# Perceiver block with routed experts: the experts' weights spread by DMA through chip memory in place of a product per pair of experts

## The chip, the cores and the metric

One core of one Trainium2 chip runs the whole kernel. The metric is the time on the device in microseconds (us). The kernel before was run three times; its median is 535.53 us.

## What is computed

The reference is one block on 256 tokens of 256 features: cross attention to a context of 4096 tokens, a causal self-attention with the difference of two softmaxes, and a mixture of experts. Each is added to the tokens and has a layer norm ahead of it. The change lies in the experts alone:

```python
probs = softmax(xf @ router_w + router_b)          # 256 tokens x 64 experts
tw, ti = top_k(probs, 8)
tw = tw / sum(tw)
for e in range(64):                                # routed experts, hidden size 64
    h = silu(xf @ w1[e] + b1[e]) @ w2[e] + b2[e]
    cw = sum(where(ti == e, tw, 0))                # weight of expert e for each token
    acc += cw[:, None] * h
shared = sum over 2 of silu(xf @ sw1 + sb1) @ sw2 + sb2     # hidden size 512 each
return x + acc + shared
```

All inputs and outputs are float32.

## The kernel before, in words

The program is written for each engine by hand, with semaphores between the engines; the order of the instructions in an engine's block is the order in which it runs them. The cross attention fills some 390 us, the self-attention runs to some 460 us, the experts from there to the end.

The experts' hidden rows are worked in 40 units of 128 rows: units 0 to 7 are the two shared experts (8 x 128 = 1024 rows), units 8 to 39 are 32 pairs of routed experts (2 x 64 rows). Each unit holds all 256 tokens as columns. Weights and tokens are split into a high and a low part in the float32r format, so that a product of full precision is a sum of three.

TensorE (the loop at L1320 to L1350) does for unit u: `hidden(u + 2)`, six products of 256 columns into one of three banks of PSUM (L1304); for a pair one more product (L1316) that spreads the weights; then the output products of unit u, which add up in `ACC` (L1348: four for a shared unit, six for a pair). So `hidden` runs two units ahead of the output. At unit 4 it transposes the routing weights (L1324), at unit 7 it adds the weighted `b2` (L1335).

The product at L1316 takes `sel`, a constant of zeros and ones that picks the two experts of pair p, and `cwT`, the transposed weights (64 experts, high and low parts on 128 partitions). It gives 128 x 256: row h holds the weight, for each token, of the expert to which hidden row h belongs. `sel` is built on POOL by four copies (L476) from `sel1`, which POOL computes at the start of the kernel (L392).

ScalarE (L677 to L690) takes SiLU of each unit from PSUM into the SBUF tile `sil` and, in the routed part, makes the high part of the `w2` of a later pair (`w2_high`, L484). POOL makes its low part (L478). VectorE (L964 to L971) has three steps a pair: `hidh` = weights x SiLU, rounded to float32r; `hid` = the same in float32; `hidl` = `hid` - `hidh`. Before the pairs it computes the router's top 8 (L945 to L955), splits the weights into `cwcat` (L957, L958) and copies the transposed weights into `cwT` (L960). `hidh`, `hidl`, SiLU and the banks of PSUM each have three buffers (FR = 3), so a pair waits for the third before it.

SyncE (SP) issues every DMA from one queue. Its last load before the experts is `sw2` (L369); after that it waits for the result (L371).

Of the kernel before, what the change touches and what calls it, by code (L numbers as in the profile page):

```python
# [5 lines left out]
F32 = mybir.dt.float32  # L6
F32R = mybir.dt.float32r
BF16 = mybir.dt.bfloat16
ACT = mybir.ActivationFunctionType
ALU = mybir.AluOpType  # L10
AX = mybir.AxisListType

P = 128
TOK, D = 256, 256
TT = TOK // P
# [19 lines left out]
AH, AD = 16, 16  # L35
# [7 lines left out]
E, EH = 64, 64  # L43
PAIRS = E // 2
TOPK = 8
SH = 1024
SHT = SH // P
# [3 lines left out]
FR = 3  # L51
WR = 6
EARLY_SPLITS = 3


# [46 lines left out]

def build(nc, x, ctxT, wq, wk, wv, wo, awq, awk1, awk2, awv, awo, lam_in, signs_in, rw, rb, w1, b1, w2, b2, sw1, sb1, sw2, sb2, out):
    with ExitStack() as ctx:
# [11 lines left out]
        def sb(name, shape, dt=F32):  # L116
            t = at(name, shape, dt, top[0])
            top[0] += size(shape, dt)
            return t
# [13 lines left out]
        def sem(name):  # L133
            return ctx.enter_context(nc.semaphore(name))
# [47 lines left out]
        sil = take("sil", [P, FR, TOK])  # L182
        hid = take("hid", [P, FR, TOK])
        hidh = take("hidh", [P, FR, TOK], F32R)
# [11 lines left out]
        cw = take("cw", [P, TT, E])  # L196
        cwcat = take("cwcat", [P, TT, 2, E], F32R)
        cwT = take("cwT", [2 * E, TOK], F32R)
        take, again = region(16 * KB)
# [6 lines left out]
        again()  # L206
        sel = take("sel", [2 * E, E, EH], F32R)
        take, again = region(8 * KB)
# [47 lines left out]
        identr = sb("identr", [P, P], F32R)  # L256
        sel1 = sb("sel1", [2 * E, E])
        lam_row = sb("lam_row", [1, AH])
# [13 lines left out]
        b1_sb = sb("b1_sb", [P, PAIRS])  # L272
        b2_sb = sb("b2_sb", [2 * E, D])
        sb1_sb = sb("sb1_sb", [P, SHT])
# [39 lines left out]

        w1_hi, w1_split, x_high, x_split, r_psum, rmax_ready, rexp_ready, cw_ready, cw_split, cwT_psum, cwT_ready = (sem(n) for n in ("w1_hi", "w1_split", "x_high", "x_split", "r_psum", "rmax_ready", "rexp_ready", "cw_ready", "cw_split", "cwT_psum", "cwT_ready"))
        w2_hi, w2_split, hid_hi = sem("w2_hi"), sem("w2_split"), sem("hid_hi")
        sel_ready, vs_zero, rdenT_ready = sem("sel_ready"), sem("vs_zero"), sem("rdenT_ready")
        h_psum, h_act, cw_psum, h_scaled, ffn_out, f_psum, res_ready = (sem(n) for n in ("h_psum", "h_act", "cw_psum", "h_scaled", "ffn_out", "f_psum", "res_ready"))
        vstep = sem("vstep")
        SMALL = 8  # L320

# [3 lines left out]
        def a_scores(h, t):  # L325

            banks, e = A_BANKS[h // 2 % 2], h % 2
            return banks[e] if t else banks[2][:, e * 2 * P:(e + 1) * 2 * P]

        block = ctx.enter_context(nc.Block())  # L330
# [3 lines left out]
        def _(sp):  # L334
# [15 lines left out]
            sp.dma_start(b1_sb[:], b1).then_inc(small_in, 16)  # L350
            for part in range(2):
                sp.dma_start(b2_sb[part * E:part * E + E, :], b2).then_inc(small_in, 16)
            sp.dma_start(sb1_sb[:], sb1).then_inc(small_in, 16)
# [14 lines left out]
            sp.wait_ge(y_psum, 1)  # L368
            sp.dma_start(sw2_sb[:], sw2.rearrange("(n p) d -> p n d", p=P)).then_inc(sw_in, 16)  # L369
            sp.wait_ge(res_ready, 1)  # L370
            sp.dma_start(out.rearrange("(t p) d -> p t d", p=P), xn[:]).then_inc(out_done, 16)  # L371
# [4 lines left out]
        def _(pool):  # L376
# [14 lines left out]
            nc.gpsimd.tensor_copy(identr[:], ident[:]).then_inc(const_ready, 1)  # L391
            nc.gpsimd.tensor_tensor(sel1[:], ident[:, 0:E], ident[:, E:2 * E], op=ALU.add).then_inc(const_ready, 1)  # L392

# [75 lines left out]
            for p in range(PAIRS):  # L469
                if p == WR:  # L470
                    inverse_deviation(2)
                    pool.wait_ge(as_psum, 3 * AH // 2)
                    pool.wait_ge(x_split, 1)
                    for k in range(4):
                        e = slice(k * E // 4, (k + 1) * E // 4)
                        nc.gpsimd.tensor_copy(sel[:, e, :], sel1[:, e].unsqueeze(2).to_broadcast([P, E // 4, EH])).then_inc(sel_ready, 1)  # L476
                pool.wait_ge(w2_hi, p + 1)
                nc.gpsimd.tensor_tensor(w2hl[:, p % WR, 1, :], w2_sb[:, p, :], w2hl[:, p % WR, 0, :].bitcast(F32), op=ALU.subtract).then_inc(w2_split, 1)  # L478
# [3 lines left out]
        def _(act):  # L482
# [195 lines left out]
            for u in range(UNITS):  # L678
                act.wait_ge(h_psum, u + 1)
                if u >= FR:  # L680
                    if u - FR < SHT:
                        act.wait_ge(ffn_out, u - FR + 1)
                    else:
                        act.wait_ge(h_scaled, u - FR - SHT + 1)
                bias = sb1_sb[:, u:u + 1] if u < SHT else b1_sb[:, u - SHT:u - SHT + 1]
                nc.scalar.activation(sil[:, u % FR, :], (S[0][:, 0, 0:TOK], S[0][:, 1, 0:TOK], S[1][:, 0, 0:TOK])[u % FR], ACT.Silu, bias=bias).then_inc(h_act, 1)  # L686
                p = u - SHT - FR + WR
                if WR <= p < PAIRS:
                    act.wait_ge(ffn_out, SHT + p - WR + 1)
                    w2_high(p)  # L690
# [3 lines left out]
        def _(dve):  # L694
            steps = [0]

            def step(ins):

                steps[0] += 1
                ins.then_inc(vstep, 1)  # L700
                dve.wait_ge(vstep, steps[0])
# [244 lines left out]
            for t in range(TT):  # L946
# [8 lines left out]
                nc.vector.tensor_scalar(cw[:, t, :], kept[:, t, :], r8[:, t:t + 1], None, ALU.mult).then_inc(cw_ready, 1)  # L955
            dve.wait_ge(cw_ready, TT)
            step(nc.vector.tensor_copy(cwcat[:, :, 0, :], cw[:]))  # L957
            nc.vector.tensor_tensor(cwcat[:, :, 1, :], cw[:], cwcat[:, :, 0, :].bitcast(F32), op=ALU.subtract).then_inc(cw_split, 1)  # L958
            dve.wait_ge(cwT_psum, 1)
            nc.vector.tensor_copy(cwT[:], MX[:, 1, 0:TOK]).then_inc(cwT_ready, 1)  # L960
            for p in range(PAIRS):
                u = SHT + p
                dve.wait_ge(cw_psum, p + 1)
                dve.wait_ge(h_act, u + 1)  # L964
                if p >= FR:
                    dve.wait_ge(ffn_out, u - FR + 1)
                spread = (S[1][:, 1, 0:TOK], MX[:, 0, 0:TOK], MX[:, 1, 0:TOK])[p % FR]
                nc.vector.tensor_tensor(hidh[:, p % FR, :], spread, sil[:, u % FR, :], op=ALU.mult).then_inc(hid_hi, 1)
                nc.vector.tensor_tensor(hid[:, p % FR, :], spread, sil[:, u % FR, :], op=ALU.mult).then_inc(hid_hi, 1)
                dve.wait_ge(hid_hi, 2 * p + 2)  # L970
                nc.vector.tensor_tensor(hidl[:, p % FR, :], hid[:, p % FR, :], hidh[:, p % FR, :].bitcast(F32), op=ALU.subtract).then_inc(h_scaled, 1)  # L971
            dve.wait_ge(f_psum, 1)
# [5 lines left out]
        def _(pe):  # L978
# [16 lines left out]
            xnT_banks = [MX[:, c, 0:TOK] for c in range(CT)]  # L995
            pe.wait_ge(const_ready, 7)
            transposed(xn, xnT_banks, xn_ready, TT, xnT_psum)
# [294 lines left out]
            def hidden(u):  # L1292
# [12 lines left out]
                last.then_inc(h_psum, 1)  # L1305
                if u >= SHT:

                    p = u - SHT
                    if p >= FR:
                        pe.wait_ge(h_scaled, p - FR + 1)  # L1310
                    dst = (S[1][:, 1, 0:TOK], MX[:, 0, 0:TOK], MX[:, 1, 0:TOK])[p % FR]
                    if p == 0:
                        pe.wait_ge(cwT_ready, 1)
                    if p % (PAIRS // 4) == 0:
                        pe.wait_ge(sel_ready, p // (PAIRS // 4) + 1)
                    mm(dst, sel[:, 2 * p:2 * p + 2, :].rearrange("k e h -> k (e h)"), cwT[:], start=True, stop=True).then_inc(cw_psum, 1)  # L1316

            hidden(0)
            hidden(1)
            for u in range(UNITS):  # L1320
                if u == SHT - 4:
                    pe.wait_ge(cw_split, 1)
                    for t in range(TT):
                        last = nc.tensor.transpose(MX[:, 1, t * P:t * P + P], cwcat.bitcast(F32).rearrange("p t k e -> p t (k e)")[:, t, :], ident[:])  # L1324
                    last.then_inc(cwT_psum, 1)
# [6 lines left out]
                if u == SHT - 1:  # L1332
                    pe.wait_ge(cwT_ready, 1)
                    for t in range(TT):
                        mm(ACC[:, t, 0:D], cwT.bitcast(F32)[:, t * P:t * P + P], b2_sb[:], start=False, stop=False)  # L1335
                if u < SHT:
# [64 lines left out]
```

## Time and profile before

| what | value |
| --- | --- |
| median of 3 runs | 535.53 us (535.02 to 536.11) |
| the profiled execution | 535.67 us |
| its span, first to last instruction | 533.9 us |
| TensorE (PE) busy | 505.8 us, 95% of the span |
| VectorE (DVE) busy | 360.1 us, 67% |
| ScalarE (ACT) busy | 290.7 us, 54% |
| GpSimd (POOL) busy | 325.8 us, 61% |
| mean granted TensorE clock | 0.973 |
| moved by DMA | 20.60 MB |

Busy times are averages over stages with different limits, so the page is only where one starts. The chain of waits is followed back from the last instruction: each piece ended what held up the piece after it, so a microsecond that is taken off an engine counts where that engine stands on the chain. PE's busy time is modelled, as matmuls are pipelined: two matmuls that start 0.12 us apart show 0.28 us each. The start times tell the pace.

### The profile page before, as it was taken

Reading aid. Unit: us, or ns where it says so; the run is one execution under the profiler, and the core shown is the slowest. Engines: PE = TensorE matmul, PEld = TensorE weight load, DVE = VectorE, ACT = ScalarE, POOL = GpSimd, SP = SyncE. Lnnn points to the kernel's source line nnn. Section 1 sums busy time; section 2 is a strip of 40 time slices with the busy share of each in tenths; the row PEclk is TensorE's granted clock in tenths of the full one; section 3 lists DMA queues with packets and bytes.
Section 4 is the critical chain, followed back from the end, with each engine's and each line's share of the span. In section 5 each row is a group of like instructions: output and inputs, shape, how many; then the busy total and the mean of one; then the engine's idle time right before and its main releaser. Section 6 shows DMA issues by size and latency. Waiting matters only on the chain.

```text
span 533.9 us, 7185 instructions
## 1 busy us (share of the span) xinstructions
PE 505.8 (95%) x2579; PEld 331.7 (62%) x2579; DVE 360.1 (67%) x579; ACT 290.7 (54%) x493; POOL 325.8 (61%) x216
## 2 busy tenths in 40 slices
PE   4999989999999999999999999999997886999997
PEld 3778765645555556555465555655575543799996
DVE  3388884977767878857978742424535997537886
ACT  2867734533557745467756363534547885234452
POOL 2423535776878998979999979667769100203441
PEclk9999999999999999999999999999998578999999
DMA  6222003000000000000000461000291000000000
GB/s 216 80 79 80 1 1 95 1 0 2 0 2 0 2 0 0 1 0 2 1 1 1 158 249 66 0 0 2 77 363 33 0 2 2 0 1 1 2 2 20
DMA packets 11643, 20.60 MB, mean 39 GB/s; under 512 B 1110, under 2 KB 7896, under 8 KB 11224
## 3 DMA queue, kind: packets, MB, share of 16 engines
q1 hardware_dynamic: 11608, 20.15, 11.0%
q8 instruction: 20, 0.33, 0.3%
q14 instruction: 15, 0.12, 0.1%
HBM read 19.88 MB, written 0.26 MB: 38 GB/s over the span
## 4 chain that ended last, share of the span: by engine, by line
PE 83%; DVE 7%; DMA 4%; ACT 3%; SPq 2%; issue 1%; POOL 0%; DVEq 0%; ACTq 0%
PE ACC L1140 22%; PE S L1129 12%; PE S L1130 11%; PE MX L1034 6%; PE ACC L1348 5%; PE S L1304 5%; PE S L1071 4%; PE MX L1048 4%; PE S L1083 4%; DMA sw_sb<-sw_dram 2%; PE S L1004 2%; SPq L367 1%; DVE mpart L754 1%; PE MX L1260 1%; DMA wq_sb<-wq_dram 1%
## 5 line engine op out<-in xcount | busy, mean ns | idle before, releaser
L421 POOL TENSOR_TENSOR sum_p<-sum_p,probs 128x512 f32<-128x512 f32 (+1 forms) x123 | 219.9, 1788 | 48.2 <-ACT probs L568 34.5
L568 ACT ACTIVATE probs<-S 128x1024 f32<-128x1024 f32 x128 | 129.6, 1025 | 124.5 <-PE S L1130 119.8
L1140 PE MATMUL ACC<-probs,V 128*64 128x512 f32 x512 | 120.2, 601 | 0.0
L760 DVE TENSOR_REDUCE mpart<-MX 128x1 f32<-128x512 f32 x126 | 86.8, 691 | 31.3 <-PE MX L1034 30.3
L1129 PE MATMUL S<-Q,K 128*128 128x512 f32 x256 | 106.6, 417 | 0.5 <-ACT probs L568 0.4
L1130 PE MATMUL S<-Q,K 65*128 65x512 f32 x256 | 101.3, 396 | 0.0
L754 DVE TENSOR_REDUCE mpart<-MX 128x2 f32<-128x1024 f32 x49 | 59.9, 1222 | 19.1 <-PE MX L1048 16.9
L1129 PEld LDWEIGHTS S<-Q,K 128*128 128x128 f32 x256 | 48.5, 189 | 38.7 <-issue 25.2
L1140 PEld LDWEIGHTS ACC<-probs,V 128*64 128x64 f32 x512 | 32.6, 136 | 58.6 <-issue 51.8
L806 DVE TENSOR_TENSOR ACC<-ACC,probs 128x512 f32<-128x512 f32 x65 | 45.0, 693 | 31.4 <-ACT probs L568 31.2
L1130 PEld LDWEIGHTS S<-Q,K 65*128 65x128 f32 x256 | 48.4, 189 | 9.2
L1034 PE MATMUL MX<-K,Q 128*128 128x512 f32 x126 | 50.3, 399 | 0.0
L478 POOL TENSOR_TENSOR w2hl<-w_sb,w2hl 128x256 fp32r<-128x256 f32 x32 | 23.4, 738 | 37.4 <-ACT w2hl L484 37.4
L403 POOL TENSOR_TENSOR cl<-raw,ch 128x1024 fp32r<-128x1024 f32 x8 | 19.1, 2389 | 39.9 <-ACT ch L484 39.8
L398 POOL TENSOR_TENSOR rstd<-var_eps,minus_half 128x2 f32<-128x2 f32 x3 | 2.1, 700 | 48.7 <-DVE var_eps L718 48.7
L686 ACT ACTIVATE sil<-S,b_sb 128x256 f32<-128x256 f32 x32 | 15.2, 474 | 28.0 <-PE S L1304 28.0
L1034 PEld LDWEIGHTS MX<-K,Q 128*128 128x128 f32 x126 | 23.7, 188 | 7.5 <-DVE mpart L760 0.9
L1348 PE MATMUL ACC<-w2hl,hidh 128*128 128x256 f32 x128 | 24.4, 284 | 0.4 <-DVE hidl L971 0.4
L1048 PE MATMUL MX<-K,Q 64*128 64x512 f32 x98 | 24.5, 496 | 0.1
L484 ACT ACTIVATE K<-kraw 64x512 fp32r<-64x512 f32 x38 | 23.7, 625 | 0.7
L1048 PEld LDWEIGHTS MX<-K,Q 64*128 64x128 f32 x98 | 9.1, 183 | 21.4 <-DVE mpart L754 9.7
L457 POOL TENSOR_TENSOR w1l<-w_sb,w1h 128x1024 fp32r<-128x1024 f32 x8 | 18.7, 2376 | 3.0 <-ACT w1h L484 3.0
(211 smaller groups left out, 904.3 us busy)
## 6 DMA issues: line engine op xcount, KB each, us to landing
w_sb<-w_dram SPq DMA_DIRECT2D x2, 4096.0 KB, 13.7
raw<-ctxT_dram SPq DMA_DIRECT2D x8, 512.0 KB, 3.7
sw_sb<-sw_dram SPq DMA_DIRECT2D x2, 1024.0 KB, 14.8
wq_sb<-wq_dram SPq DMA_DIRECT2D x1, 1024.0 KB, 6.6
wo_sb<-wo_dram SPq DMA_DIRECT2D x1, 1024.0 KB, 5.0
awk_sb<-awk_dram SPq DMA_DIRECT2D x2, 512.0 KB, 5.0
awq_sb<-awq_dram SPq DMA_DIRECT2D x1, 512.0 KB, 3.6
xs<-x_dram SPq DMA_DIRECT2D x1, 256.0 KB, 2.8
```

Of the source, the lines that this page charges most:

```text
L421: nc.gpsimd.tensor_tensor(total[:, cols], total[:, cols], probs[:, T % RING, cols], op=ALU.add).then_inc(psum_added, 1)
L568: nc.scalar.activation(probs[:, T % RING], S[T % 2].rearrange("p u q -> p (u q)"), ACT.Exp, scale=XSCALE).then_inc(probs_ready, 1)
L754: nc.vector.tensor_reduce(mpart[:, c, u:u + 2], src[:], AX.X, ALU.max).then_inc(mx_reduced, 2)
L760: nc.vector.tensor_reduce(mpart[:, c, u:u + 1], MX[:, i % 2, :], AX.X, ALU.max).then_inc(mx_reduced, 1)
L806: nc.vector.tensor_tensor(ACC[:, 1, :], ACC[:, 1, :], probs[:, T % RING, 0:CHUNK], op=ALU.add).then_inc(vsum, 1)
L1034: mm(MX[:, i % 2, :], Q1[g % 2][:, u * P:u * P + P], K1[g % 2][:, c * CHUNK:(c + 1) * CHUNK], start=True, stop=True).then_inc(mx_filled, 1)
L1048: last = mm(dst[:, w, :], Q1[g % 2][rows, q:q + P], K[g % 2][rows, c * CHUNK:(c + 1) * CHUNK], start=True, stop=True)
L1129: mm(S[T % 2][:, half, :], K1[g % 2][:, keys], Q1[g % 2][:, cols], start=True, stop=False)
L1130: last = mm(S[T % 2][:, half, :], K2[g % 2][0:HD + 1, keys], Q2[g % 2][0:HD + 1, cols], start=False, stop=True)
L1140: last = mm(ACC[HD * b:HD * b + HD, 0, :], V[:, t, g * HD:g * HD + HD], probs[:, T % RING, b * 512:b * 512 + 512], start=(t == 0), stop=(t ...
L1304: last = mm(dst, w, a, start=(k == 0), stop=(k == len(terms) - 1))
L1348: last = mm(ACC[:, t, 0:D], a[:, t * P:t * P + P], w, start=False, stop=(u == UNITS - 1 and k == len(terms) - 1))
```

## The change

The weights of a pair no longer come from a product. VectorE copies the transposed weights to `cwT` in plain float32 (64 partitions, no split), SP stores that tile to a scratch tensor in chip memory, waits for the store, and loads it back with each expert's row repeated over the 64 partitions of its hidden rows. One batch is two pairs and two DMAs (one for each half of the partitions); the tile `spread` has 16 slots, so eight batches are in flight, and a later batch waits for the scaling of the pairs that held its slots. `sel`, `sel1`, `cwcat`, the product and their instructions on POOL, VectorE and TensorE go. In the routed part ScalarE writes SiLU to a bank of PSUM that the product used to fill, and VectorE's second step writes the float32 form beside it in the same bank, in place of the SBUF tiles `sil` and `hid`. The transposes stand at unit 2, the third shared unit, in place of unit 4.

```diff
+SLOTS_CW = 16
+BATCHES = SLOTS_CW // 2
+CW_AT = 2
...
-        cwcat = take("cwcat", [P, TT, 2, E], F32R)
-        cwT = take("cwT", [2 * E, TOK], F32R)
+        cwT = take("cwT", [E, TOK])
...
-        sel = take("sel", [2 * E, E, EH], F32R)
+        spread = take("spread", [P, SLOTS_CW, TOK])
...
-        b2_sb = sb("b2_sb", [2 * E, D])
+        b2_sb = sb("b2_sb", [E, D])
...
+        def routed(p):
+            bank = (S[1][:, 1], MX[:, 0], MX[:, 1])[p % FR]
+            return bank[:, 0:TOK], bank[:, TOK:2 * TOK]
...
-            for part in range(2):
-                sp.dma_start(b2_sb[part * E:part * E + E, :], b2).then_inc(small_in, 16)
+            sp.dma_start(b2_sb[:], b2).then_inc(small_in, 16)
...
+            sp.wait_ge(cwT_ready, 1)
+            sp.dma_start(cw_dram, cwT[:]).then_inc(cw_out, 16)
+            sp.wait_ge(cw_out, 16)
+            cw_v = cw_dram.rearrange("(n s e) t -> n e s t", s=2, e=2)
+            for n in range(PAIRS // 2):
+                if n >= BATCHES:
+                    sp.wait_ge(h_scaled, 2 * (n - BATCHES) + 2)
+                for e in range(2):
+                    i = n % BATCHES * 2
+                    sp.dma_start(spread[EH * e:EH * e + EH, i:i + 2, :], cw_v[n, e].unsqueeze(0).to_broadcast([EH, 2, TOK])).then_inc(spread_in[n % BATCHES], 16)
             sp.wait_ge(res_ready, 1)
...
-            nc.gpsimd.tensor_tensor(sel1[:], ident[:, 0:E], ident[:, E:2 * E], op=ALU.add).then_inc(const_ready, 1)
...
                 if p == WR:
                     inverse_deviation(2)
-                    pool.wait_ge(as_psum, 3 * AH // 2)
-                    pool.wait_ge(x_split, 1)
-                    for k in range(4):
-                        e = slice(k * E // 4, (k + 1) * E // 4)
-                        nc.gpsimd.tensor_copy(sel[:, e, :], sel1[:, e].unsqueeze(2).to_broadcast([P, E // 4, EH])).then_inc(sel_ready, 1)
...
-                nc.scalar.activation(sil[:, u % FR, :], (S[0][:, 0, 0:TOK], S[0][:, 1, 0:TOK], S[1][:, 0, 0:TOK])[u % FR], ACT.Silu, bias=bias).then_inc(h_act, 1)
+                nc.scalar.activation(sil[:, u % FR, :] if u < SHT else routed(u - SHT)[0], (S[0][:, 0, 0:TOK], S[0][:, 1, 0:TOK], S[1][:, 0, 0:TOK])[u % FR], ACT.Silu, bias=bias).then_inc(h_act, 1)
...
-            dve.wait_ge(cw_ready, TT)
-            step(nc.vector.tensor_copy(cwcat[:, :, 0, :], cw[:]))
-            nc.vector.tensor_tensor(cwcat[:, :, 1, :], cw[:], cwcat[:, :, 0, :].bitcast(F32), op=ALU.subtract).then_inc(cw_split, 1)
             dve.wait_ge(cwT_psum, 1)
-            nc.vector.tensor_copy(cwT[:], MX[:, 1, 0:TOK]).then_inc(cwT_ready, 1)
+            nc.vector.tensor_copy(cwT[:], MX[0:E, 1, 0:TOK]).then_inc(cwT_ready, 1)
             for p in range(PAIRS):
                 u = SHT + p
-                dve.wait_ge(cw_psum, p + 1)
+                dve.wait_ge(spread_in[p // 2 % BATCHES], 32 * (p // SLOTS_CW + 1))
...
-                spread = (S[1][:, 1, 0:TOK], MX[:, 0, 0:TOK], MX[:, 1, 0:TOK])[p % FR]
-                nc.vector.tensor_tensor(hidh[:, p % FR, :], spread, sil[:, u % FR, :], op=ALU.mult).then_inc(hid_hi, 1)
-                nc.vector.tensor_tensor(hid[:, p % FR, :], spread, sil[:, u % FR, :], op=ALU.mult).then_inc(hid_hi, 1)
+                nc.vector.tensor_tensor(hidh[:, p % FR, :], spread[:, p % SLOTS_CW, :], routed(p)[0], op=ALU.mult).then_inc(hid_hi, 1)
+                nc.vector.tensor_tensor(routed(p)[1], spread[:, p % SLOTS_CW, :], routed(p)[0], op=ALU.mult).then_inc(hid_hi, 1)
                 dve.wait_ge(hid_hi, 2 * p + 2)
-                nc.vector.tensor_tensor(hidl[:, p % FR, :], hid[:, p % FR, :], hidh[:, p % FR, :].bitcast(F32), op=ALU.subtract).then_inc(h_scaled, 1)
+                nc.vector.tensor_tensor(hidl[:, p % FR, :], routed(p)[1], hidh[:, p % FR, :].bitcast(F32), op=ALU.subtract).then_inc(h_scaled, 1)
...
-                if u >= SHT:
-
-                    p = u - SHT
-                    if p >= FR:
-                        pe.wait_ge(h_scaled, p - FR + 1)
-                    dst = (S[1][:, 1, 0:TOK], MX[:, 0, 0:TOK], MX[:, 1, 0:TOK])[p % FR]
-                    if p == 0:
-                        pe.wait_ge(cwT_ready, 1)
-                    if p % (PAIRS // 4) == 0:
-                        pe.wait_ge(sel_ready, p // (PAIRS // 4) + 1)
-                    mm(dst, sel[:, 2 * p:2 * p + 2, :].rearrange("k e h -> k (e h)"), cwT[:], start=True, stop=True).then_inc(cw_psum, 1)
...
-                if u == SHT - 4:
-                    pe.wait_ge(cw_split, 1)
+                if u == CW_AT:
+                    pe.wait_ge(cw_ready, TT)
                     for t in range(TT):
-                        last = nc.tensor.transpose(MX[:, 1, t * P:t * P + P], cwcat.bitcast(F32).rearrange("p t k e -> p t (k e)")[:, t, :], ident[:])
+                        last = nc.tensor.transpose(MX[0:E, 1, t * P:t * P + P], cw[:, t, :], ident[:])
```

## Rows read from the trace of the kernel before

**Rows 1.** Chain of waits, last pairs and end: start, us, engine and line.

```profile
525.38 0.72 PE S L1304 x6
526.10 0.12 PE S L1316
526.22 0.72 PE ACC L1348 x6
526.94 0.73 PE S L1304 x6
...
527.70 0.48 ACT sil L686
...
528.26 0.42 DVE hidh L968
...
529.05 0.44 DVE hidl L971
...
529.62 0.96 PE ACC L1348 x6
...
530.61 0.69 DVE xn L973
```

**Rows 2.** Windows, routed experts: engines' busy us (instructions), PEclk, DMA share, GB/s.

```profile
478.00:528.00 50.00, 50.00 (x410) 49.68 (x409) 39.18 (x93) 22.91 (x58) 19.21 (x26) 1.00 0.00 1
```

**Rows 3.** Chain of waits, shared units and the first pair's output.

```profile
470.92 0.71 PE S L1304 x6
...
474.07 0.22 PE MX L1324 x2
...
482.55 0.71 PE ACC L1348 x6
```

**Rows 4.** Timeline of VectorE: start, us; in brackets the idle time before.

```profile
469.72 0.25 DVE L955 TENSOR_SCALAR cw<-kept,r 128x64 f32<-128x64 f32 x1
...
474.33 0.42 DVE L960 CAST cwT<-MX 128x256 fp32r<-128x256 f32 x1 [3.77 <-PE MX L1324]
478.79 0.43 DVE L968 TENSOR_TENSOR hidh<-S,sil 128x256 fp32r<-128x256 f32 x1 [4.03 <-ACT sil L686]
```

**Rows 5.** Line L476 on POOL: ns least, median, most; first and last start.

```profile
L476 POOL CAST sel<-sel x4: 1036/1040/1042, 464.1 to 467.0; 128x1024 fp32r<-128x1024 f32 x4
```

**Rows 6.** DMA: the output's issue, KB, us to landing; the context tiles' landing.

```profile
out_dram<-xn SPq DMA_DIRECT2D x1, 256.0 KB, 2.1
...
raw<-ctxT_dram SPq DMA_DIRECT2D x8, 512.0 KB, 3.7
...
DMA to landing us min/median/max: 3.5/3.7/8.5
```

**Rows 7.** Waits of SP: line, waited for, us in total, times, longest.

```profile
SPq L371 <- DVE xn L973: 139.4, 1, 139.4
```

**Rows 8.** Windows, while w2 is loaded.

```profile
384.00:394.00 10.00, 9.01 (x68) 6.96 (x67) 6.92 (x14) 0.61 (x2) 5.86 (x4) 1.00 1.04 347
```

**Rows 9.** Timeline of VectorE and POOL in one pair; all steps of hidl.

```profile
484.58 0.42 DVE L968 TENSOR_TENSOR hidh<-S,sil 128x256 fp32r<-128x256 f32 x1 [0.33 <-ACT sil L686]
...
485.37 0.52 DVE L971 TENSOR_TENSOR hidl<-hid,hidh 128x256 fp32r<-128x256 f32 x1
486.14 0.42 DVE L968 TENSOR_TENSOR hidh<-MX,sil 128x256 fp32r<-128x256 f32 x1 [0.25 <-ACT sil L686]
...
484.88 0.74 POOL L478 TENSOR_TENSOR w2hl<-w_sb,w2hl 128x256 fp32r<-128x256 f32 x1 [16.84 <-ACT w2hl L484]
...
L971 DVE TENSOR_TENSOR hidl<-hid,hidh x32: 424/524/527, 479.6 to 529.1; 128x256 fp32r<-128x256 f32 x32
```

**Rows 10.** Groups by line and shape, whole span: busy us, mean ns, idle before.

```profile
L806 DVE TENSOR_TENSOR ACC<-ACC,probs 128x512 f32<-128x512 f32 x65 | 45.0, 693 | 31.4 <-ACT probs L568 31.2
```

**Rows 11.** Line L484 on ScalarE where it writes w2hl.

```profile
L484 ACT ACTIVATE w2hl<-w_sb x32: 403/407/408, 406.5 to 523.4; 128x256 fp32r<-128x256 f32 x32
```

**Rows 12.** Timeline of POOL at the start.

```profile
4.81 0.70 POOL L398 TENSOR_TENSOR rstd<-var_eps,minus_half 128x2 f32<-128x2 f32 x1 [1.76 <-DVE var_eps L718]
```

More of the change, by code:

```diff
@@ L100, in reduced, with build @@
     return FILLS * g
-def build(nc, x, ctxT, wq, wk, wv, wo, awq, awk1, awk2, awv, awo, lam_in, signs_in, rw, rb, w1, b1, w2, b2, sw1, sb1, sw2, sb2, out):
+def build(nc, x, ctxT, wq, wk, wv, wo, awq, awk1, awk2, awv, awo, lam_in, signs_in, rw, rb, w1, b1, w2, b2, sw1, sb1, sw2, sb2, cw_dram, out):
     with ExitStack() as ctx:
@@ L182, in build @@
         sil = take("sil", [P, FR, TOK])
-        hid = take("hid", [P, FR, TOK])
         hidh = take("hidh", [P, FR, TOK], F32R)
@@ L256, in build @@
         identr = sb("identr", [P, P], F32R)
-        sel1 = sb("sel1", [2 * E, E])
         lam_row = sb("lam_row", [1, AH])
@@ L313, in build @@
         rden_ready, rdenT_psum, onT_ready = sem("rden_ready"), sem("rdenT_psum"), sem("onT_ready")
-        w1_hi, w1_split, x_high, x_split, r_psum, rmax_ready, rexp_ready, cw_ready, cw_split, cwT_psum, cwT_ready = (sem(n) for n in ("w1_hi", "w1_split", "x_high", "x_split", "r_psum", "rmax_ready", "rexp_ready", "cw_ready", "cw_split", "cwT_psum", "cwT_ready"))
+        w1_hi, w1_split, x_high, x_split, r_psum, rmax_ready, rexp_ready, cw_ready, cwT_psum, cwT_ready = (sem(n) for n in ("w1_hi", "w1_split", "x_high", "x_split", "r_psum", "rmax_ready", "rexp_ready", "cw_ready", "cwT_psum", "cwT_ready"))
         w2_hi, w2_split, hid_hi = sem("w2_hi"), sem("w2_split"), sem("hid_hi")
-        sel_ready, vs_zero, rdenT_ready = sem("sel_ready"), sem("vs_zero"), sem("rdenT_ready")
-        h_psum, h_act, cw_psum, h_scaled, ffn_out, f_psum, res_ready = (sem(n) for n in ("h_psum", "h_act", "cw_psum", "h_scaled", "ffn_out", "f_psum", "res_ready"))
+        vs_zero, rdenT_ready = sem("vs_zero"), sem("rdenT_ready")
+        cw_out, spread_in = sem("cw_out"), [sem(f"spread_in{i}") for i in range(BATCHES)]
+        h_psum, h_act, h_scaled, ffn_out, f_psum, res_ready = (sem(n) for n in ("h_psum", "h_act", "h_scaled", "ffn_out", "f_psum", "res_ready"))
         vstep = sem("vstep")
-        SMALL = 8
+        SMALL = 7
         A_BANKS = ((S[0][:, 0], S[0][:, 1], S[1][:, 0]), (S[1][:, 1], ACC[:, 0], ACC[:, 1]))
@@ L995, in _ @@
             xnT_banks = [MX[:, c, 0:TOK] for c in range(CT)]
-            pe.wait_ge(const_ready, 7)
+            pe.wait_ge(const_ready, 6)
             transposed(xn, xnT_banks, xn_ready, TT, xnT_psum)
@@ L1334, in _ @@
                     for t in range(TT):
-                        mm(ACC[:, t, 0:D], cwT.bitcast(F32)[:, t * P:t * P + P], b2_sb[:], start=False, stop=False)
+                        mm(ACC[:, t, 0:D], cwT[:, t * P:t * P + P], b2_sb[:], start=False, stop=False)
                 if u < SHT:
@@ L1397 @@
     y = nc.dram_tensor("out_dram", (TOK, D), F32, kind="ExternalOutput").ap()
-    build(nc, out=y, **args)
+    cw = nc.dram_tensor("cw_scratch", (E, TOK), F32, kind="Internal").ap()
+    build(nc, cw_dram=cw, out=y, **args)
     r = run(nc, [feeds], core_ids=[0])
```

## Prediction

> **What bounds the kernel now.** I read the chain of waits first, because only work on it can move the end. Its last microseconds [rows 1] show a strict rhythm on TensorE: six products of `hidden` (L1304, 0.72 us), one product of L1316 (0.12), six products of the output (L1348, 0.72), and again; then, behind the last `hidden`, a tail of SiLU, three VectorE steps, the last output products and the residual. The piece L1316 stands on that chain 32 times, the first at 478.17 us and always with 0.12 us; its last but one is in the rows. So one pair of experts costs 0.72 + 0.12 + 0.72 = 1.56 us, and each matmul of 256 columns costs 0.12. The windows view then says whether anything else limits this stretch: from 478 to 528 us TensorE is busy 50.00 of 50.00 us at granted clock 1.00, VectorE 39.18, and DMA moves 1 GB/s [rows 2]. The routed experts are bound by the number of TensorE's products, and the DMA engines stand idle beside them. That is what the change trades on.
>
> **Removed from TensorE.** The product L1316 spread one pair's weights over 128 partitions, once per pair. The tail starts at the end of `hidden` of the last pair, and the last L1316 comes behind that, while SiLU already runs [rows 1]; so 31 of the 32 stand ahead of the tail. 31 x 0.12 = 3.72 us. Nothing replaces them on TensorE: the transposes stay two of them (0.22 us), only two units earlier, and the b2 product keeps its four matmuls of 256 columns, with 64 rows in place of 128. The sum is made against the profiled execution's own 535.67 us (span 533.90 and 1.77 around it), which stands 0.14 above the median of the runs, 535.53. 535.67 - 3.72 = 531.95; against the median, 531.81.
>
> **The earlier transposes.** At unit 2 TensorE now waits for all of `cw`. TensorE comes to that place at 470.92 [rows 3]; VectorE writes the last `cw` at 469.72 + 0.25 = 469.97 [rows 4], 0.95 us before. Behind the wait stands the whole stream of TensorE, so a late `cw` would cost in full, but it rather becomes earlier: the four POOL copies into `sel`, 1.04 us each [rows 5], which ran beside the router's VectorE steps, are gone, and so are two VectorE steps on `cwcat` behind `cw`. Cost 0, gain 0, the margin covers it.
>
> **The new way of the weights.** Transposes 470.92 + 0.22 = 471.14. In the old kernel `cwT` was ready 474.33 + 0.42 - 474.29 = 0.46 us after the transposes' end [rows 3, 4], so now at 471.60. SP then stores 64 KB to chip memory. Its nearest row is the output, 256 KB, which lands 2.1 us after its issue [rows 6]: 473.7. SP waits for that, and issues the copies: two DMAs per batch of two pairs, each 64 partitions x 2 rows of 1 KB, 128 KB. For the landing of a first batch (256 KB) I take 3.7 us, the median of the 512 KB context tiles, the nearest in size; the ends are 2.1 (the output) and 8.5 (the slowest context tile) [rows 6]. First weights at 477.4, between 475.8 and 482.2. VectorE asks for them at 478.79 [rows 4], so by the middle value nothing waits. TensorE needs the first scaled pair only at its first routed output, 482.55 [rows 3] less three products, 482.19; three VectorE steps (1.31) and the 0.13 us between `hidl` and L1348 in the tail put the last harmless arrival at 480.75. Only the upper end is late, by 1.5 us, once: 533.3. SP itself had been waiting 139.4 us for the end [rows 7]; nothing is queued behind its new waits except the output store, whose wait comes far later than the last copy. On VectorE the new wait for a batch stands ahead of all that is left of its work, and TensorE waits for that, pair by pair.
>
> **Feeding the pairs.** Sixteen slots hold eight batches; the ninth waits for the scaling of the first two pairs, and is wanted 14 pairs after that, 14 x 1.44 = 20 us. A batch must come every 2 x 1.44 = 2.88 us, which is 256 KB / 2.88 = 91 GB/s. The nearest row is the load of `w2`, whose rows in memory are 1 KB too: 347 GB/s from 384 to 394 us [rows 8], 0.76 us for a batch. No row shows 64 partitions that all read the same 1 KB; the price lies between 0.76 us and, with every DMA alone for the output's 2.1 us, 4.2 us per batch. I take the lower end, since in rows 8 several transfers stood in the queue as the copies will. The Trainium skill (SBUF — State Buffer, "Can I just issue two DMAs to hit both halves?" and the port swizzle before it) speaks against the layout: a DMA to partitions 0 to 63 reaches half the ports, 196 GB/s at 1 MiB, and a second one to the other half adds only 6%. By that a batch would take an estimated 1.3 us, a margin of 2.2 in place of 3.8 over 2.88, and the sum would be the same; no run so far shows it.
>
> **VectorE and ScalarE.** A pair takes VectorE 485.37 + 0.52 - 484.58 = 1.31 us, then it waits 0.25 us for SiLU [rows 9]. Its limit falls from 1.56 to 1.44, still above 1.31. The operands change place: all three steps now read one operand from PSUM, and the second writes PSUM. For that the bounds are the rows of 512 columns: the sum that reads and writes PSUM takes 0.693 [rows 10], the residual, which reads PSUM and writes SBUF, 0.69 [rows 1]. Difference 0, and I take 0. The upper end is the largest lengthening that a step of this pair shows, 0.10 us between the shortest and the median `hidl` [rows 9], on the two other steps as well: 1.31 + 0.20 = 1.51 us. The lower end is that `hidl` loses its 0.10: 1.21. SiLU written to PSUM is in no row; the same 0.10 bounds it, once, in the tail. The step `hidl` takes 0.424 at its shortest, 0.524 at the median [rows 9]; in the steady state it starts while POOL's step on `w2hl` runs (484.88 to 485.62). The Trainium skill (SBUF — State Buffer, "SBUF: two separate sides") has a rule that fits: a VectorE step with two SBUF inputs and a GpSimd step that reads SBUF shut each other out. By it `hidl` with an input in PSUM would take 0.42 and the pair 1.21 us. Either way 1.44 is kept. ScalarE has 0.48 for SiLU [rows 1] and 0.41 for `w2hl` [rows 11] a pair, far below 1.44. The latency also holds: from the end of one `hidden` to the end of `hidl` 529.49 - 527.67 = 1.82 us in the tail [rows 1], and the output products of that pair come 4 x 0.72 = 2.88 us after.
>
> **Edits with no price.** `sel1` leaves POOL's queue at the start: POOL's first deviation waits 1.76 us for VectorE anyway [rows 12]. One `b2` load less, hundreds of microseconds before its use.
>
> **Rivals.** (a) *Nothing saved*: the product filled time that TensorE would wait anyway. Against it: no idle in 50 us [rows 2], each piece separately on the chain. Time 535.5.
> (b) *VectorE becomes the pace*: PSUM operands lengthen its steps to the 1.51 us a pair of the upper end. Saved 31 x (1.56 - 1.51) = 1.6: 534.0. It decides from 1.44 us a pair on. For it: ScalarE's writes and VectorE's in one bank are new. Against: rows 10.
> (c) *The copies become the pace*, the case on the other side: every copy reads one row of memory 64 times, and if each of the 32 DMAs takes 2.1 us by itself, a pair takes 2.1 us. The last batch lands at 473.7 + 32 x 2.1 = 540.9; two pairs of VectorE (2.6) give 543.5 for the last `hidl`, which was at 529.49, so 14.0 later: 549.5. It decides where two copies take over 2.88 us, and makes the kernel slower from about 3.1 on. For it: copies of 128 KB, one row read by many, half the partitions each. Against: 347 GB/s with several transfers in the queue [rows 8].
> (d) *The first weights come late*, by up to 1.5 us: 533.3. For it: two transfers in a row with a wait between. Against: 3.3 us between 477.4 and 480.75.
>
> **How the numbers follow.** What a measurement of this kernel can tell from no change is about 0.2%, 1.07 us. The forecast has 0.80, (a) 0.04, (b) 0.05, (c) 0.08, (d) 0.03. (c) gets most of the rest because its price is the only one without a near row. Faster by over 0.2%: the forecast, most of (b) and (d), 0.85. Within it: (a) and the rest of (b) and (d), 0.07. Slower: (c), 0.08. The predicted time is 531.8. The low end is 530.9: the forecast less 0.3 for shorter steps in the tail and 0.6 for the scatter of a median (the three runs reach from 535.02 to 536.11). The high end is 534.0, which takes in (b) and (d); (a) and (c) stay out, 0.12 in all, and some scatter.
>
> **What would show it.** Right: in the profile after, no L1316 piece, a pair of 1.44 us on the chain, TensorE busy without a gap through the routed experts, VectorE idle 0.13 to 0.23 us before `hidh` and released by SiLU, first copies landed before 478.8, DMA around 90 GB/s with bursts. Wrong: `hidh` released by a DMA on `spread` (c or d: c if it repeats, d if it happens once), TensorE waiting for `hidl` with VectorE never idle (b), or a gap before the transposes at unit 2.

## The result and the profile after

The changed kernel takes 532.59 us, the median of five runs, against 536.11 us for five runs of the kernel before: ratio 0.9928, 95% interval 0.9906 to 0.9951. That is 3.52 us less. The forecast was 531.8 us with a range from 530.9 to 534.0; of the 0.8 us between it and the result, 0.58 is the kernel before itself, whose median was 535.53 when the forecast was made.

The chain of waits of the changed kernel, the biases at unit 7 and the end (start, us, engine and line):

```profile
470.56 0.22 PE MX L1320 x2
...
479.39 1.06 PE ACC L1331 x4
480.45 1.06 PE ACC L1344 x4
...
521.81 0.72 PE S L1311 x6
522.53 0.72 PE ACC L1344 x6
523.25 0.73 PE S L1311 x6
...
524.01 0.46 ACT MX L697
...
525.34 0.43 DVE hidl L978
...
525.91 0.96 PE ACC L1344 x6
...
526.90 0.69 DVE xn L980
```

The two groups at unit 7, the b2 product and the output products behind it, were shorter in the chain of the kernel before:

```profile
479.99 0.87 PE ACC L1335 x4
480.86 0.86 PE ACC L1348 x4
```

The 0.12 us piece between the two groups of [rows 1] is gone, so a pair is 0.72 + 0.72 = 1.44 us. The tail is the same, with SiLU 0.46 in place of 0.48. The windows view of the routed experts, VectorE's steps and the lines of the DMAs:

```profile
478.00:524.00 46.00, 46.00 (x374) 45.29 (x373) 36.44 (x93) 22.42 (x57) 19.25 (x26) 1.00 0.25 79
```

```profile
484.23 0.42 DVE L975 TENSOR_TENSOR hidh<-spread,S 128x256 fp32r<-128x256 f32 x1 [0.20 <-ACT S L697]
484.57 0.42 DVE L976 TENSOR_TENSOR S<-spread,S 128x256 f32<-128x256 f32 x1
485.02 0.42 DVE L978 TENSOR_TENSOR hidl<-S,hidh 128x256 fp32r<-128x256 f32 x1
485.67 0.42 DVE L975 TENSOR_TENSOR hidh<-spread,MX 128x256 fp32r<-128x256 f32 x1 [0.22 <-ACT MX L697]
```

```profile
spread<-cw_scratch SPq DMA_DIRECT2D x32, 128.0 KB, 3.0
...
cw_scratch<-cwT SPq DMA_DIRECT2D x1, 64.0 KB, 1.9
```

TensorE is still busy without a gap at clock 1.00, as in [rows 2], but now DMA moves 79 GB/s beside it. VectorE takes 485.02 + 0.42 - 484.23 = 1.21 us a pair and then waits 0.22 us, released by ScalarE's SiLU and by no DMA.

The time of a whole run scatters by up to 1% between executions (530.95 to 536.04 us for the changed kernel in e10 below), and most of that lies ahead of the experts. So I also read one stretch of each profile, **the stage**: from the start of the router's first product (462.91 us before, 462.57 after) to the end of the span. Before it is 533.9 - 462.91 = 70.99 us, after 530.2 - 462.57 = 67.63: 3.36 us less. The other 0.34 us of the two spans lie ahead of the stage, and nothing here shows that they come from the change. The stage repeats well: the changed kernel, profiled again, gave 67.63, and the version with one bias product 66.55 and 66.57, though its two spans differ by 2.2 us. The profile gives a span to 0.1 us only, so stages that differ by less than that are alike. In the table each ratio is to the kernel before, run on the same chip.

| kernel | us (median) | ratio to before, 95% | stage, us | to the changed kernel |
| --- | --- | --- | --- | --- |
| before | 536.11 | 1 | 70.99 | +3.36 |
| changed | 532.59 | 0.9928 (0.9906 to 0.9951) | 67.63 | |
| e1 product put back | 536.72 | 1.0013 (1.0000 to 1.0025) | 71.43 | +3.80 |
| e2 b2 product of 128 rows | 531.34 | 0.9914 (0.9900 to 0.9928) | 67.22 | -0.41 |
| e3 transposes at unit 6 | 536.26 | 1.0002 (0.9986 to 1.0018) | 71.59 | +3.96 |
| e4 SiLU and product in SBUF | 537.02 | 1.0021 (1.0010 to 1.0033) | 72.60 | +4.97 |
| e5 four slots | 534.08 | 0.9958 (0.9946 to 0.9971) | 68.75 | +1.12 |
| e6 no copies | 533.23 | 0.9945 (0.9933 to 0.9957) | 67.89 | +0.26 |
| e7 transposes at unit 4 | 532.68 | 0.9931 (0.9919 to 0.9943) | 67.68 | +0.05 |
| e8 one bias product | 531.85 | 0.9932 (0.9913 to 0.9951) | 66.55 | -1.08 |
| e9 copies of four pairs | 534.28 (one run) | | 67.61 | -0.02 |
| e10 changed again | 532.89 | 0.9950 (0.9929 to 0.9971) | 67.63 | 0.00 |
| e11 one bias product again | 531.65 | 0.9915 (0.9892 to 0.9939) | 66.57 | -1.06 |

### The profile page after: what moved, and what is told of

The parts are those of the page before. It is cut to its first block, busy times and chain, and to the rows that moved or that the text cites. A ratio compares the mean times of both kernels' runs of the same rounds, so it can differ in the third digit from the quotient of the medians.

```text
span 530.2 us, 7141 instructions
## 1 busy us (share of the span) xinstructions
PE 502.0 (95%) x2547; PEld 327.8 (62%) x2547; DVE 356.1 (67%) x577; ACT 290.8 (55%) x493; POOL 321.7 (61%) x211
## 4 chain that ended last, share of the span: by engine, by line
PE 84%; DVE 6%; ACT 3%; DMA 3%; issue 1%; SPq 1%; POOL 0%; DVEq 0%; ACTq 0%
PE ACC L1147 22%; PE S L1136 13%; PE S L1137 11%; PE MX L1041 6%; PE ACC L1344 5%; PE S L1311 5%; PE S L1078 4%; PE MX L1055 4%; PE S L1090 4%; DMA sw_sb<-sw_dram 2%; PE S L1011 2%; PE MX L1267 2%; DVE mpart L765 1%; SPq L373 1%; ACT ex L653 1%
## 5 line engine op out<-in xcount | busy, mean ns | idle before, releaser
L1344 PEld LDWEIGHTS ACC<-w2hl,hidh 128*128 128x128 f32 x128 | 19.9, 192 | 0.7 <-issue 0.7
```

Of the source, the lines that this page charges most:

```text
L1344: last = mm(ACC[:, t, 0:D], a[:, t * P:t * P + P], w, start=False, stop=(u == UNITS - 1 and k == len(terms) - 1))
```

## The experiments

All start from the changed kernel.

**e1: one product per pair put back.**

```diff
+                if u >= SHT:
+                    spare = (S[0][:, 0, TOK:2 * TOK], S[0][:, 1, TOK:2 * TOK], S[1][:, 0, TOK:2 * TOK])[u % FR]
+                    mm(spare, wh[:, 0, n], xh[:, 0, :], start=True, stop=True)
                 for k, (w, a) in enumerate(terms):
```

> The changed kernel with one product of 256 columns per pair put back on TensorE, ahead of the six of `hidden`, into the unused half of the same PSUM bank; nobody reads it. Theory (TensorE's products set the pace, each costs 0.12 us of the chain): 32 x 0.12 = 3.84 us more than the changed kernel, 536.4 against 532.6, a pair at 1.56 us again, VectorE idle 0.34 us before `hidh`. Rival (a) (the product filled time that TensorE waits anyway): no change, 532.6, a pair still 1.44 us.

Measured: 3.80 us more in the stage, and the pair is back at 1.56 us. Its chain of waits:

```profile
484.10 0.12 PE S L1312
484.22 0.72 PE S L1314 x6
484.94 0.72 PE ACC L1347 x6
485.66 0.12 PE S L1312
```

Rival (a) falls: a product that nobody reads costs its 0.12 us each time. All the rest of the change was in place, so the gain is the product's and not that of another part.

**e2: the b2 product with 128 rows.**

```diff
-        cwT = take("cwT", [E, TOK])
+        cwT = take("cwT", [2 * E, TOK])
...
-        b2_sb = sb("b2_sb", [E, D])
+        b2_sb = sb("b2_sb", [2 * E, D])
...
+            for part in range(2):
+                sp.dma_start(b2_sb[part * E:part * E + E, :], b2).then_inc(small_in, 16)
...
+                    nc.gpsimd.memset(cwT[E:2 * E, :], 0.0).then_inc(cwT_fill, 1)
```

> The changed kernel with the b2 product back at 128 rows: `b2` loaded twice, rows 64 to 127 of `cwT` set to zero by POOL. In the changed profile four products of b2 and the four after them take 1.06 us each group, before 0.87 and 0.86, 0.39 us in all that my sum had at nothing. Theory (a switch between 128 and 64 rows keeps the weights of the next product from being loaded ahead, once on the way in and once on the way out): groups of 0.87 and 0.86 again, 0.4 us less, 532.2. Rival (plain float32 weights in place of float32r ones cost it): groups stay at 1.06, 532.6.

Measured: 0.41 us less. The chain of e2, then TensorE's weight loads (PEld) around the same place in the changed kernel and in e2:

```profile
480.41 0.87 PE ACC L1338 x4
481.28 0.86 PE ACC L1351 x4
```

```profile
479.00 0.19 PEld L1311 LDWEIGHTS S<-xh,w1l 128*128 128x128 f32 x1
479.32 0.73 PEld L1331 LDWEIGHTS ACC<-b_sb,cwT 64*128 64x128 f32 x4
480.38 0.73 PEld L1344 LDWEIGHTS ACC<-sw_sb,sil 128*128 128x128 f32 x4 [0.33 <-issue]
```

```profile
480.13 0.74 PEld L1338 LDWEIGHTS ACC<-b_sb,cwT 128*128 128x128 f32 x4
480.90 0.84 PEld L1351 LDWEIGHTS ACC<-sw_sb,sil 128*128 128x128 f32 x4
```

The weights in e2 are plain float32 as in the changed kernel, so the type is not the cause. It is the 64 rows: in the changed kernel the load behind them starts 0.33 us after the one before it ended, at the place of the switch, and in e2 0.03 us after (480.13 + 0.74 = 480.87).

**e3 and e7: the transposes later.** The edit is `CW_AT = 6` and `CW_AT = 4`.

> The changed kernel with the transposes of the routing weights at unit 6 in place of unit 2, 4 x 1.58 = 6.32 us later. In the changed profile the first batch lands at about 473.85 + 3.0 = 476.8, so here at 483.1; three VectorE steps (1.21) and 0.14 put the first routed output at 484.45 in place of 482.22. Theory (the way of the weights is hidden only up to some 480.9, and then costs in full, once): 2.2 us more, 534.8, one wait of `hidh` for a DMA on `spread`. Rival (VectorE catches up out of its idle time, or the way is longer than I count): 532.6, or over 536.

> The changed kernel with the transposes at unit 4, where the kernel before had them, 2 x 1.58 = 3.16 us later. The first batch lands at 476.8 + 3.2 = 480.0 on the changed kernel's time line, VectorE asks at 478.40 and must have it by 480.9. Theory: `hidh` waits 1.6 us for a DMA on `spread`, once, and TensorE does not: no change, 532.6 within 0.3 us in the stage. Rival (the landing scatters by more than the 0.9 us left, or the move to unit 2 was needed): slower by the lateness and by a lower clock behind it, 534 or more.

e7 came out as expected, 0.05 us more, which is no difference: `hidh` waits for the copies, once, and TensorE does not notice. So the transposes' place at unit 2, the third shared unit, isn't needed for the time; it gives a margin. e3 lost 3.96 us and not 2.2. The lateness itself is as counted: VectorE starts on the first weights 484.36 - 478.12 = 6.24 us after the start of the transposes (483.1 - 476.88 = 6.22 expected), and TensorE waits 2.26 us. TensorE's timeline, the chain of e3 and its windows show the rest:

```profile
485.72 0.55 PE L1344 MATMUL ACC<-w2hl,hidh 128*128 128x256 f32 x2 [2.26 <-DVE hidl L978]
```

```profile
485.72 1.41 PE ACC L1344 x6
487.13 1.28 PE S L1311 x6
488.41 1.20 PE ACC L1344 x6
489.61 0.71 PE S L1311 x6
```

```profile
485.00:486.00 1.00, 0.28 (x2) 0.31 (x3) 0.97 (x4) 0.00 (x0) 0.00 (x0) 0.99 0.65 216
486.00:487.00 1.00, 1.00 (x7) 1.00 (x6) 0.97 (x4) 0.00 (x0) 0.00 (x0) 0.50 0.60 197
...
488.00:489.00 1.00, 1.00 (x6) 1.00 (x6) 0.01 (x1) 0.55 (x2) 0.00 (x0) 0.50 0.69 201
489.00:490.00 1.00, 1.00 (x9) 1.00 (x8) 0.97 (x3) 0.23 (x1) 0.70 (x1) 0.81 0.70 210
490.00:492.00 2.00, 2.00 (x19) 2.00 (x18) 1.27 (x4) 0.98 (x3) 0.78 (x2) 1.00 0.59 193
```

TensorE stood still for 2.26 us; after that its granted clock is 0.50, the lower of its two levels, until some 489 us, and three groups take 1.41 + 1.28 + 1.20 = 3.89 us in place of 2.16. That is 1.73 us more: 2.26 + 1.73 = 3.99, against 3.96 in the stage. Neither side of the expectation had this.

**e4: SiLU and the float32 product back in SBUF.**

```diff
-                nc.scalar.activation(sil[:, u % FR, :] if u < SHT else routed(u - SHT)[0], (S[0][:, 0, 0:TOK], S[0][:, 1, 0:TOK], S[1][:, 0, 0:TOK])[u % FR], ACT.Silu, bias=bias).then_inc(h_act, 1)
+                nc.scalar.activation(sil[:, u % FR, :], (S[0][:, 0, 0:TOK], S[0][:, 1, 0:TOK], S[1][:, 0, 0:TOK])[u % FR], ACT.Silu, bias=bias).then_inc(h_act, 1)
...
-                nc.vector.tensor_tensor(routed(p)[1], spread[:, p % SLOTS_CW, :], routed(p)[0], op=ALU.mult).then_inc(hid_hi, 1)
+                nc.vector.tensor_tensor(hid[:, p % FR, :], spread[:, p % SLOTS_CW, :], sil[:, u % FR, :], op=ALU.mult).then_inc(hid_hi, 1)
```

`hidh` and `hidl` read `sil` and `hid` likewise.

> The changed kernel with SiLU and the float32 product back in the SBUF tiles `sil` and `hid`, while the weights stay in SBUF: all three VectorE steps of a pair read two SBUF operands, and POOL's step on `w2hl` (0.74 us) runs once a pair. Theory (such steps and POOL's shut each other out, so the PSUM part is needed for the gain): `hidh`, `hid` and `hidl` above 0.42 us, a pair of VectorE between 1.31 and 1.95 us; the upper end would make VectorE the pace, 31 x 0.51 = 16 us more, the lower end nothing; I expect some 1.6 us a pair and 5 us more, 537.6, with TensorE waiting for `hidl`. Rival (the place of the operands is free, as rows 10 against rows 1 suggest): steps of 0.42, no change, 532.6.

Measured: 4.97 us more, close to the 5 that I expected. The windows of e4 show TensorE no longer full and VectorE at its limit; the steps of `hid`, and the timeline of VectorE and POOL:

```profile
490.00:500.00 10.00, 9.18 (x72) 8.83 (x72) 9.80 (x20) 4.57 (x12) 5.09 (x6) 1.00 0.23 79
```

```profile
L977 DVE TENSOR_TENSOR hid<-spread,sil x32: 410/416/971, 479.1 to 530.2; 128x256 f32<-128x256 f32 x32
```

```profile
501.07 0.97 POOL L490 TENSOR_TENSOR w2hl<-w_sb,w2hl 128x256 fp32r<-128x256 f32 x1 [1.38 <-ACT w2hl L496]
...
501.36 0.97 DVE L977 TENSOR_TENSOR hid<-spread,sil 128x256 f32<-128x256 f32 x1
```

Once a pair one of VectorE's steps takes 0.85 to 0.97 us in place of 0.42, and ends behind POOL's: here at 502.33 against 502.04, and in all 26 pairs beside which POOL works 0.27 to 0.30 us after it. POOL's own step, 0.74 us in the changed kernel, takes up to 1.03. The copies alone, without the move to PSUM, would have made the kernel slower than it was (ratio 1.0021, interval 1.0010 to 1.0033). The rival, that the place of the operands is free, falls.

**e5: four slots.** The edit is `SLOTS_CW = 4`.

> The changed kernel with 4 slots in place of 16, so two batches of two pairs. A batch's copies are issued when the batch two before is scaled: second issue 0.65 us later, landing 2.9 after that, then two pairs of VectorE (2.42): 6.0 us for two batches, 3.0 per batch against TensorE's 2.88. Theory (what hides a copy's 3 us is the number of slots ahead, not the rate): `hidh` released by a DMA on `spread` again and again, 14 x 0.13 = 1.8 us more, 534.4. Rival (two batches are enough): 532.6. If short waits of TensorE lower its granted clock as the wait of 2.26 us did in the run with the transposes at unit 6, well above 534.4.

Measured: 1.12 us more, on the theory's side but smaller. The waits of e5 (us in total, times, longest), and its chain from the first late copy on:

```profile
DVE hidh L975 <- DMA spread<-cw_scratch: 8.0, 13, 0.9
```

```profile
485.66 0.57 SPq L386
...
486.28 2.81 DMA spread<-cw_scratch
...
491.48 0.57 SPq L386
...
521.10 0.57 SPq L386
...
526.61 0.43 DVE hidl L978
```

`hidh` does wait for the copies 13 times. The chain is seven turns of one loop: SP issues a copy, the copy lands, VectorE scales its two pairs, and SP issues the next copy into their slots. The other batch goes round beside it, so a turn serves four pairs, for which TensorE needs 4 x 1.44 = 5.76 us. I had counted 6.0 us for a turn. The seven took 526.61 + 0.43 - 485.66 = 41.38 us, 5.91 each, and so 41.38 - 7 x 5.76 = 1.06 us too long: the size of the loop was wrong, not its kind. A scaled pair stands ready 0.95 us before its output products (2.88 us less the 525.77 - 523.98 = 1.79 from the end of `hidden` to `hidl` less 0.14). That slack keeps TensorE at its pace up to some 508 us, but it saves nothing at the end, where the last output products come right behind the last `hidl`. The granted clock stayed at 1.00.

**e6: no copies.**

```diff
-                    sp.dma_start(spread[EH * e:EH * e + EH, i:i + 2, :], cw_v[n, e].unsqueeze(0).to_broadcast([EH, 2, TOK])).then_inc(spread_in[n % BATCHES], 16)
...
+                    nc.gpsimd.memset(spread[:], 0.125).then_inc(spread_in[0], 1)
```

> The changed kernel without the 32 copies: POOL sets `spread` to a constant once, and VectorE waits for that alone. It leaves out the routing weights of the experts' hidden rows, so the output is not the reference's. Theory (the copies are hidden and disturb no engine): no change within 0.3 us, 532.6, and a pair of 1.44 us. Rival (79 GB/s of copies slow TensorE, VectorE or ScalarE at SBUF): faster than the changed kernel, with shorter steps on some engine.

Measured: 0.26 us more, which is the experiment's own doing. POOL's memset holds up VectorE's router, in the timelines of e6, where the long step of `prob` ends with the memset (468.33 and 468.29):

```profile
464.77 3.52 POOL L482 MEMSET spread<- 128x4096 f32 x1 [3.06 <-DVE xl L734]
...
466.04 2.29 DVE L955 TENSOR_SCALAR prob<-pexp,prec 128x64 f32<-128x64 f32 x1
```

The same step takes 0.25 us for the second half of the tokens. So `cw` is late for the transposes of unit 2 by a little. From the end of the transposes to the end of the span it is 531.6 - 472.21 = 59.39 us without the copies and 530.2 - 470.78 = 59.42 with them, the same: 4 MB of copies cost nothing that can be seen.

**e8 and e11: both biases in one product of 128 rows.**

```diff
+            sp.dma_start(b2_sb[E:E + 2, :], sb2).then_inc(small_in, 16)
...
+            nc.gpsimd.memset(b2_sb[:], 0.0).then_inc(pool_const, 1)
...
+                    nc.gpsimd.memset(cwT[E:2 * E, :], 1.0).then_inc(cwT_fill, 1)
...
-                    for t in range(TT):
-                        mm(ACC[:, t, 0:D], ones[0:2, :], sb2_sb[:], start=True, stop=False)
```

> The changed kernel with both biases in one product of 128 rows: `b2` in rows 0 to 63, `sb2` in rows 64 and 65, zeros below, against weights whose rows 64 to 127 are one; the product of 2 rows for `sb2` at unit 0 goes. Theory (a switch to fewer rows costs 0.19 us on the way in and 0.19 on the way out, and the 2-row product pays it too): the b2 switch 0.39 us, the 2-row product 1.06 and 0.20 behind it: 1.65 us less than the changed kernel, 530.9. Rival (only the b2 switch counts): 0.4 less, 532.2.

> The version with both biases in one product once more: in the profile from the first router product to the end 66.55 us, 1.1 below the changed kernel, and so 4.6 us below the kernel before, 531.5 or so. If the 1.1 us of one profile was scatter, no difference to the changed kernel.

Measured: 1.08 and 1.06 us less than the changed kernel, between the theory's 1.65 and the rival's 0.4. The chain of e8 at unit 0 shows where the other 0.57 went:

```profile
468.61 0.41 ACT pexp L694 x2
...
469.03 1.28 ACT L703
...
470.33 0.48 ACT sil L703
...
470.94 1.10 PE ACC L1349 x4
```

The piece of 1.28 us is an ACT_TABLE_LOAD that ScalarE runs between the router's exponentials and the first SiLU. The 2-row product had filled TensorE's wait for it. The first output now starts 4.59 us into the stage in place of 5.35, so 0.76 is gained of that product's 1.06. Its group takes 1.10, as the one behind the 2-row product did (1.06), and not 0.86: TensorE waits for SiLU there, and loads the group's weights only behind it. So e8 does not tell what the 2-row product pays at its ends by itself. This version is ahead of both kernels by the stage; by the whole runs it is ahead of the kernel before (0.9932 and 0.9915), while its interval and the changed kernel's overlap.

**e9: copies for four pairs.**

```diff
-BATCHES = SLOTS_CW // 2
+BATCHES = SLOTS_CW // 4
...
-                    sp.dma_start(spread[EH * e:EH * e + EH, i:i + 2, :], cw_v[n, e].unsqueeze(0).to_broadcast([EH, 2, TOK])).then_inc(spread_in[n % BATCHES], 16)
+                    sp.dma_start(spread[EH * e:EH * e + EH, i:i + 4, :], cw_v[n, e].unsqueeze(0).to_broadcast([EH, 4, TOK])).then_inc(spread_in[n % BATCHES], 16)
```

> The changed kernel with copies of 256 KB (64 partitions x 4 rows) for four pairs at once: 16 DMAs in place of 32, four batches in the same 16 slots. In the changed profile SP issues one copy of 128 KB each 0.65 us, which is 201 GB/s, the rate that the windows show (200 GB/s from 476 to 483 us, DMA share 0.62). Theory (the rate of the copies is SP's pace of issue; the engines are 0.62 busy): issues still some 0.65 us apart, over 300 GB/s, DMA share near 1. Rival 1 (half the partitions reach half the ports, 196 GB/s): still 200 GB/s, and the issues or landings stretch to twice the time. Rival 2 (each descriptor costs SP's queue its time): issues 1.3 us apart, 200 GB/s, share 0.62. The time stays within 0.4 us of the changed kernel by all three.

Issues still came some 0.65 us apart, but the rate rose only a little. The windows of e9, and for the same part of the stage the changed kernel's:

```profile
480.00:482.00 2.00, 2.00 (x13) 1.73 (x12) 1.18 (x3) 0.80 (x2) 0.00 (x0) 1.00 1.13 228
482.00:484.00 2.00, 2.00 (x12) 1.54 (x11) 1.19 (x3) 0.10 (x1) 0.00 (x0) 1.00 1.14 227
```

```profile
476.00:483.00 7.00, 7.00 (x44) 6.16 (x44) 2.56 (x7) 1.82 (x4) 0.00 (x0) 1.00 0.62 200
```

With copies of 128 KB the pace of issue sets 200 GB/s with the DMA engines 0.62 busy; with 256 KB they are full at 228 GB/s, where `w2` in [rows 8] reached 347. So both the theory and rival 1 hold in part: two limits lie close together. As no edit set copies to 128 partitions against these, that the 64 partitions are what lowers the ceiling is argued, not shown.

**e10** is the changed kernel again:

> The changed kernel itself once more, beside the next run on the same chip: 3.5 us below the kernel before, from the first router product to the end 67.6 us in the profile.

Its stage was 67.63 and its ratio 0.9950 (0.9929 to 0.9971), 2.9 us below the kernel before on that chip in place of 3.5.

## Why the prediction was right, and where it missed

- *What bounds the kernel*: right. TensorE's products set the pace of the routed experts; e1 puts 0.12 us back per product.
- *31 x 0.12 = 3.72 us less*: right in size. The stage fell by 3.36, which is 3.72 less the 0.39 below to within 0.03. One reading beside it was wrong: the chain of waits holds the product 31 times, not 32, as the last one runs beside SiLU. The sum used 31.
- *"The b2 product keeps its four matmuls of 256 columns, with 64 rows in place of 128"*, at no price: **this step failed**. It cost 0.39 us (1.06 + 1.06 against 0.87 + 0.86). The Trainium skill (TensorEngine Tiling (Array Packing), "Key Properties") says that a change of the tiling mode drains TensorE. By that a 64-row product among 128-row ones would pay at both ends, if it runs in a mode of its own; the profiles agree, with weights of 64*128 among 128*128 and 0.19 us for the group of each end, and e2 takes it back.
- *The earlier transposes*: right, and with more room than I gave. The last `cw` was done at 468.31 + 0.25 = 468.56, 2.0 us before TensorE came to the transposes, since POOL's copies into `sel` had lengthened the router's steps. Beside them `prob`, `kept` and `cw` of the first half of the tokens took 0.87, 0.39 and 0.53 us before; they take 0.25, 0.23 and 0.25 now, which makes 1.06 us, and `cw` is done 1.07 us earlier in the stage. That is read from the two traces, as no run puts POOL's copies back. e6 shows the other side of that: one long POOL step there makes `cw` late.
- *The first weights*: right. I had the first batch 477.40 - 470.92 = 6.48 us after the transposes' start; e3 measures 6.24.
- *Feeding the pairs*: right in its result, as e6 shows, but the lower end that I took (0.76 us a batch) was wrong: SP's issues give 2 x 0.65 = 1.3 us. The Trainium skill (SBUF — State Buffer, "Door 1: The DMA port swizzle") gives some 218 GB/s as the limit of a DMA to 64 partitions. e9 went a little above that, to 228, with copies to both halves of the partitions in the queue. The prediction's estimate from the Trainium skill's 196 GB/s came to 1.3 us too, but that is chance: in the changed kernel the pace of issue set it.
- *VectorE*: 1.21 us a pair, the lower end. The bounds that I drew from rows 10 and rows 1 held for PSUM, but they could not see what SBUF would have cost. The Trainium skill's rule on the shared port (SBUF — State Buffer, "SBUF: two separate sides") said more than those rows, and e4 bears it out: with two SBUF operands a step waits for POOL's, up to 0.97 us against 0.42.
- *Rival (d)*, weights late by 1.5 us, may be priced too low. e3 shows that a wait of TensorE of 2.26 us cost 3.96, as the granted clock fell to 0.50 behind it; what a wait of 1.5 us would cost no run shows.
- *Rival (c)* did not come; a copy landed in 3.0 us, but many were under way at once. e5 shows that it needs the slots to be so.

## What to carry to other kernels

When TensorE is full and DMA idle, a product that only repeats rows over partitions can become a copy through chip memory, if a few microseconds of lead and enough slots hide the round trip. Then look at where the operands come to lie: moving one from PSUM to SBUF can make VectorE and POOL wait for each other, and keeping the other operand in PSUM avoids it. A small product of fewer rows in a stream of 128-row ones is worth padding (0.41 us here), and a wait as long as e3's 2.26 us should be priced with the lower clock that followed it; e5's waits of TensorE, 0.69 us at the most, left the clock at 1.00.

## What was not expected of the hardware

A product of 64 rows between products of 128 cost 0.39 us beyond its own time. After TensorE stood still for 2.26 us its granted clock was 0.50 for some 3 us, at a further 1.73 us. And beside a POOL memset of 3.52 us a VectorE step of 0.25 us took 2.29, until the memset was over.
